# Gathered rows added between the last dense steps, in landing order, and a routing product moved behind a dense step

**Trace summary.** The page is one execution under the profiler, slowest core; times in us unless marked ns, Lnnn a source line. Parts: engine busy times, 40 slices in busy tenths (PEclk is TensorE's granted clock), DMA queues, the critical chain, the costliest instruction groups (busy, mean ns, idle before and its releaser), DMA issues.

```text
span 111.0 us, 1606 instructions
## 1 busy us (share of the span) xinstructions
PE 92.9 (84%) x493; PEld 69.7 (63%) x493; DVE 70.2 (63%) x158; ACT 53.9 (49%) x81; POOL 52.0 (47%) x79
## 2 busy tenths in 40 slices
PE   4990199999999995899999999999999999994000
PEld 1340244578797764588888888888888888894000
DVE  0258985929648889899999821784422402446991
ACT  1304991599589980278856754344444221223000
POOL 6882898299800055777338994200000027773000
PEclk9999656999999999999999999999999999999755
DMA  2769999999999403467996626722222026676154
GB/s 43 203 249 405 390 345 387 388 387 387 385 384 339 179 21 108 151 167 222 305 297 244 194 95 195 190 93 94 94 94 92 12 91 201 214 202 199 49 189 173
DMA packets 12087, 23.48 MB, mean 211 GB/s; under 512 B 1888, under 2 KB 2144, under 8 KB 12080
## 3 DMA queue, kind: packets, MB, share of 16 engines
q1 hardware_dynamic: 9584, 17.86, 44.0%
q0 software_dynamic: 1680, 5.51, 17.9%
q10 hardware_dynamic: 816, 0.02, 0.4%
HBM read 17.62 MB, written 5.77 MB: 211 GB/s over the span
## 4 chain that ended last, share of the span: by engine, by line
PE 65%; DVE 16%; issue 6%; DMA 6%; POOL 2%; SPq 1%; ACT 1%; DVEq 0%; POOLq 0%; ACTq 0%
PE ps_f L1000 32%; PE ps_f L977 8%; DMA x_sb<-in_x_dram 6%; PE ps_tr L964 5%; PE ps_a L977 5%; DVE x_sb L838 3%; PE ps_f L991 3%; PE ps_cols L977 2%; POOL x_sb L402 2%; PE ps_a L899 2%; PE ps_cols L887 2%; PE ps_g L921 1%; DVE x_sb L628 1%; DVE dev L632 1%; DVE oh L644 1%
## 5 line engine op out<-in xcount | busy, mean ns | idle before, releaser
L422 POOL DMA_INDIRECT xg<-xn_rows,idx x13 | 16.3, 1257 | 18.8 <-DVE idx L649 10.0
L428 POOL DMA_INDIRECT y_sb<-y_rows,y_pair x8 | 8.1, 1013 | 22.9 <-DMA y_rows<-r_sb 20.8
L658 DVE TENSOR_TENSOR xT_lo<-ps_tr,xT_hi 128x512 fp32r<-128x512 f32 x13 | 8.9, 687 | 13.6 <-ACT xT_hi L507 13.6
L653 DVE TENSOR_TENSOR w_lo<-w_raw,w_hi 128x1024 fp32r<-128x1024 f32 x14 | 16.8, 1235 | 0.0
L500 ACT ACTIVATE w_hi<-w_raw 128x1024 fp32r<-128x1024 f32 x16 | 16.2, 1047 | 0.0
L1000 PE MATMUL ps_f<-w_hi,xT_lo 128*128 (+1 forms) x52 | 15.2, 414 | 0.0
L507 ACT ACTIVATE xT_hi<-ps_tr 128x512 fp32r<-128x512 f32 x13 | 7.8, 599 | 14.2 <-PE ps_tr L964 14.2
L1000 PE MATMUL ps_f<-w_hi,xT_hi 128*128 (+1 forms) x52 | 14.1, 392 | 0.0
L1000 PE MATMUL ps_f<-w_lo,xT_hi 128*128 (+1 forms) x52 | 14.1, 392 | 0.0
L514 ACT ACTIVATE r_sb<-ps_f 128x512 f32<-128x512 f32 x13 | 7.8, 600 | 11.7 <-PE ps_f L1000 11.7
L867 PE MATMUL ps_g<-warm 128*128 128x512 bf16 x33 | 10.5, 465 | 1.4 <-POOL warm L346 1.4
(11 more groups left out here) (184 smaller groups left out, 169.8 us busy)
## 6 DMA issues: line engine op xcount, KB each, us to landing
w_raw<-in_L_ffn_W_e_dram SPq DMA_DIRECT2D x8, 1024.0 KB, 14.5
y_rows<-r_sb SPq DMA_DIRECT2D x13, 256.0 KB, 2.0
ctx_sb<-in_ctx_dram SPq DMA_DIRECT2D x8, 256.0 KB, 7.3
x_sb<-in_x_dram SPq DMA_DIRECT2D x4, 256.0 KB, 4.8
xn_rows<-dev SPq DMA_DIRECT2D x4, 256.0 KB, 2.7
out_dram<-x_sb SPq DMA_DIRECT2D x3, 256.0 KB, 2.0
bias<-in_L_ffn_b_e_dram SPq DMA_DIRECT2D x2, 256.0 KB, 9.3
y_rows<-zeros SPq DMA_DIRECT2D x1, 256.0 KB, 3.1
```

The lines of the kernel that those rows point to most:

```text
L422: pool.indirect_dma_start(out=xg[:, i % RING, :], out_offset=None, in_=xn_rows[:, :], in_offset=bass.IndirectOffsetOnAxis(ap=idx[:, i:i + ...
L428: pool.indirect_dma_start(out=y_sb[c][:, t, :], out_offset=None, in_=y_rows[0:rows, :], in_offset=bass.IndirectOffsetOnAxis(ap=y_pair[:, c ...
L653: dve.tensor_tensor(w_lo[:, e, KHALF[half], :], w_raw[:, e, KHALF[half], :], w_hi[:, e, KHALF[half], :].bitcast(F32), ALU.subtract).then_i ...
L658: dve.tensor_tensor(xT_lo[:, i % 2, :, :], ps_tr[i % 2][:, :].rearrange("p (k m) -> p k m", k=KC), xT_hi[:, i % 2, :, :].bitcast(F32), ALU ...
```

**Old kernel.**

| | before |
|---|---|
| median of 3 runs | 113.49 us |
| the profiled execution, its time | 112.77 us |
| the profiled execution, its span | 111.0 us |
| mean granted TensorE clock | 0.937 |
| PE busy | 92.9 us (84%) |
| DVE busy | 70.2 us (63%) |
| ACT busy | 53.9 us (49%) |
| POOL busy | 52.0 us (47%) |
| 13 gathers of `xg` (L422) on POOL, mean; longest | 1257 ns; 1812 ns |
| 8 gathers of `y_sb` (L428) on POOL, mean | 1013 ns |
| first gather of `y_sb` (L428), start | 90.82 us |
| dense bias of the third tile (L665), start | 98.47 us |

**Computes.**

```python
x = x + fake_quant(layernorm(x)) @ fake_quant(ctx)       # x: (2, 256, 512)
xn = layernorm(x)
logits = xn @ W_gate + b_gate                            # 8 experts
_, top_idx = jax.lax.top_k(logits, 2)
y_all = relu(einsum('bsd,edh->bseh', xn, W_e) + b_e)     # W_e: (8, 512, 512)
x = x + take_along_axis(y_all, top_idx[..., None], 2).mean(2)
```

**Change tried.** VectorE's closing sequence is written out step by step. The additions of gathered rows stand between the bias and accumulate steps of the last dense expert, the first set (`y_sb[0]`) ahead of the second. Each tile has a semaphore of its own (`x_at`) that orders its additions. In TensorE's program, `index_all()` stands behind the last four matmuls of the dense step of tile 3 (expert 0) instead of ahead of them.

```diff
-        y_added = sem("y_added")
+        x_at = [sem(f"x_at{t}") for t in range(T)]
...
-            def add_y(t, c, cols, done):
-                dve.tensor_tensor(x_sb[:, t, cols], x_sb[:, t, cols], y_sb[c][:, t, cols], ALU.add).then_inc(done, 1)
-
-            for t in range(T - 1):
-                add_bias(T + t, t, ps_last, 1)
-                if t:
-                    accumulate(T + t - 1, t - 1, acc_done)
-            for half in range(2):
+            def add_y(t, c, step, cols=slice(0, H), done=None):
+                dve.wait_ge(ld_y[t][c], 16)
+                if step:
+                    dve.wait_ge(x_at[t], step)
+                dve.tensor_tensor(x_sb[:, t, cols], x_sb[:, t, cols], y_sb[c][:, t, cols],
+                                  ALU.add).then_inc(done or x_at[t], 1)
+
+            def add_last(t, step, relus):
+                dve.wait_ge(dense_relu, T + relus)
+                dve.wait_ge(x_at[t], step)
+                dve.tensor_tensor(x_sb[:, t, :], x_sb[:, t, :], z_sb[:, t, :], ALU.add).then_inc(x_at[t], 1)
+
+            def add_bias_half(half):
                 dve.wait_ge(dense_done, 2 * T + half)
-                dve.wait_ge(acc_done, T)
                 dve.scalar_tensor_tensor(out=z_sb[:, T - 1, HALF[half]], in0=ps_half[half], scalar=rstd[:, T - 1:T],
                                          in1=bias[:, 1, HALF[half]], op0=ALU.mult, op1=ALU.add).then_inc(z_done, 1)
-            accumulate(2 * T - 2, T - 2, acc_done)
-            dve.wait_ge(dense_relu, 2 * T + 1)
-            dve.tensor_tensor(x_sb[:, T - 1, :], x_sb[:, T - 1, :], z_sb[:, T - 1, :], ALU.add).then_inc(acc_done, 1)
-            for t in range(T):
-                dve.wait_ge(ld_y[t][0], 16)
-                dve.wait_ge(acc_done, T + t + 1)
-                add_y(t, 0, slice(0, H), y_added)
-                dve.wait_ge(ld_y[t][1], 16)
-                dve.wait_ge(y_added, t + 1)
-                if t < T - 1:
-                    add_y(t, 1, slice(0, H), out_ready)
+
+            add_bias(T, 0, ps_last, 1)
+            dve.wait_ge(acc_done, T)
+            add_y(0, 0, 0)
+            add_bias(T + 1, 1, ps_last, 1)
+            add_last(0, 1, 1)
+            add_y(1, 0, 0)
+            add_last(1, 1, 2)
+            add_y(2, 0, 0)
+            add_bias(T + 2, 2, ps_last, 1)
+            add_y(3, 0, 0)
+            add_bias_half(0)
+            add_last(2, 1, 3)
+            add_y(0, 1, 2, done=out_ready)
+            add_bias_half(1)
+            add_y(1, 1, 2, done=out_ready)
+            add_last(3, 1, 5)
+            add_y(2, 1, 2, done=out_ready)
             for half in range(2):
-                add_y(T - 1, 1, HALF[half], out_ready)
+                add_y(3, 1, 2, HALF[half], out_ready)
...
             dense(2, 0, ps_first[2][:, :], between=(lambda: index(0), lambda: index(1)))
-            dense(3, 0, ps_first[3][:, :], between=(lambda: None, index_all))
+            dense(3, 0, ps_first[3][:, :])
+            index_all()
             keep_warm(2, ps_tr[1])
```

**Outcome.** The kernel now needs 2.8% less time.

The changed kernel took 109.38 us (median of 5 runs, 108.59 to 110.97) beside 113.31 us for the kernel before (5 runs), a ratio of 0.9717 with a 95% interval of 0.9657 to 0.9776: about 3.2 us less. The ratio leaves out executions in which the chip was in a slower state, so it is not the quotient of the two medians. Two later series of the same kernel gave 0.9702 (0.9608 to 0.9796) and 0.9676 (0.957 to 0.9783).

A forecast was written before the change was run, and what follows sets the result against it. The prediction took TensorE to set the time up to the last matmul and VectorE behind it. Gains of 3.0 us at the end and 0.6 us at the product sum to 3.6: 109.9 us from 113.49, range 109.0 to 111.2.

The forecast's parts named there:

- the gather's last landing (103.7): At the kernel's end: the eighth gather lands at 103.7, before VectorE reaches its addition at 104.9, so no wait.
- VectorE's own chain: From the third dense bias (99.1 instead of 98.5) VectorE works back to back, 6.4 to 6.6 us, ending near 105.7.
- the term of 3.0 us: Behind the last matmul: additions drawn into VectorE's waits let it end near 105.7 instead of 108.75, 3.0 us less.
- The product: Block lists' product waited 1.13 us for VectorE; moved, TensorE gains up to 1.1 us, of which about 0.6 survives.
- the one idle time counted: VectorE's 0.37 us idle before the first low part, claimed as all by which it can follow TensorE's gain.
- The way to slower: Busy VectorE stretches all eight GpSimd gathers from 1.01 to 1.81 us, time about 115.0 us; called unlikely, slower chance 0.01.
- The sum: Whole kernel: 3.0 us off the end plus 0.6 us from the product, 3.6 us less than 113.49 us.

The follow-up runs named there:

- profile with the 107.7 us span: Third profile of the whole change, rerun unaltered against the kernel before: 109.87 us (4 runs), ratio 0.9676; the profiled execution took 109.69 us.

**Why the prediction was right on the time, and what was wrong in it.**

**The measured outcome.** The kernel became about 3.2 us faster (109.38 us from 113.31, ratio 0.9717) mainly because four of VectorE's nine additions of gathered rows now run in its waits ahead of the last matmul's end, and two more stand ahead of its last accumulate step. VectorE ended 7.45 us behind the last matmul before and 4.83 to 5.19 us in three profiles of the change. With the new order alone the kernel took 109.98 us beside 113.18; with the moved product alone 112.37.

**Who sets the end: right for before, wrong for after.** Before, nine additions ran from 103.01 to 108.75 with no wait for data. The prediction held that the gather's last landing (103.7) would come before its addition (104.9). That step failed. In every profile of the change VectorE waited for it, 0.47, 1.15 and 1.29 us. With the last of the eight gathers left out, VectorE ended 3.89 us behind the last matmul, so 0.94 to 1.30 us of what the new order frees are lost to that landing.

**Why the last gather lands late.** It landed 2.4 us behind the last matmul before and 4.05 to 4.41 us behind it after. In the profile with the 107.7 us span the difference of 2.0 us has three parts: the first gather started 0.64 us later against the last matmul (9.84 us ahead of it, 10.48 before), the eight starts were spread over 9.69 in place of 9.22 us, and the last one took 4.53 in place of 3.64 us. The third part is the change's own doing: tile 0 is finished early, its store starts at 101.11, and it is in flight together with the last gather. In four profiles with output stores in flight the last gather took 4.04 to 4.70 us, in four without (or with one for its last 0.2 us) 3.56 to 3.68. With one wait more, which holds the output stores back until the last gather has landed, it took 3.6 us and VectorE had no wait; that the gathers began 0.6 to 0.8 us sooner in that run helped too. The Trainium skill, DMA: Bandwidth & Descriptors, section "Issuing engines are not separate DMA queues", says that transfers started by different engines run on the same 16 DMA engines and interleave there; the trace agrees, in both directions: the gather went from 3.64 to 4.53 us, the three first output stores from a median of 2.0 to one of 3.4 us. The first two parts are not pinned on the change. The first gather waits for the store of the twelfth block, which took 2.63 us here and 2.0 before. It also took 2.0 in two kernels that have the change's code up to there (the second set's additions moved to the end, the output stores held back), and there the first gather stood 10.49 us ahead of the last matmul; with the product moved alone the store took 2.56 and the gather stood 9.92 us ahead. The store was slow in just those profiles where a 16 KB instruction transfer began within 0.3 us of its issue; no run tested that link.

**VectorE's own chain: over-priced.** The prediction let VectorE fall behind TensorE only at the third dense bias. It did so at the second, 0.1 to 0.3 us, as it waited 1.47 to 1.63 us for the first gather to land; the third started 2.0 to 2.1 us ahead of the last matmul's end and not 2.2, a small miss. The larger miss is the price of the chain behind it. The prediction took 0.68 us for each full addition and let VectorE end 4.4 us behind the last matmul; the run with the last gather left out measured 3.89, with 5.92 us from the third dense bias to the end in place of 6.6. The 0.68 is the length of one instruction. In the new order neighbours near the end work on different tiles, and full additions start 0.60 to 0.61 us apart (99.80, 100.40 and 102.05, 102.66); in the old order the second addition of a tile had to wait for the first, and their starts lay 0.79 us apart (103.01 and 103.80 in the chain of waits). The Trainium skill, VectorE: DVE Perf Modes, section "The DRAIN you can't avoid", says that the next instruction does not start until the pipeline is empty, and that one which is not held starts earlier. The trace agrees with the latter: independent additions of 0.68 us start 0.60 apart. So the term of 3.0 us held two errors of opposite sign, and that they nearly cancelled is luck. VectorE's work alone would have given 3.56 us (7.45 less 3.89), the landing took back about 0.9 to 1.3, and 2.3 to 2.6 us were left.

**The product: right, a little small.** The prediction had TensorE gain up to 1.1 us at the moved block lists' product and keep about 0.6, as far as VectorE's low parts can follow. Predicted 0.6 us, measured 0.77 in the trace and 0.6 in the times (ratio 0.9945, interval 0.9884 to 1.0005). The mechanism was as told. TensorE had gained 1.01 us by the first block (6.31 us from the first index copy to the first block's bias matmul, 7.32 before) and lost about 0.25 at the fourth block's low part. The term mis-sized is how far VectorE could follow: that low part came 0.56 us earlier against the first index copy (17.76 in place of 18.32), not the 0.37 of the one idle time counted.

**The way to slower did not come.** The prediction's rival was that a busier VectorE stretches all eight gathers on GpSimd to 1.81 us. They took 1.01 us each but for two or three of 1.08 to 1.43. A stretched one is in the profile with only the product moved too (1.34), where VectorE has its old order, so the busier VectorE is not shown to be its cause.

**The sum.** 3.6 us were forecast. The profile with the 107.7 us span shows 0.78 and 2.28 us, together 3.1, and 0.3 at the head that belongs to neither part; the three series of times gave 3.2 to 3.7. The forecast was 109.9 us and the measured median 109.38; single runs of the changed kernel lie 2.4 us apart, so the half microsecond between them carries no cause.

**What to carry to other kernels.**

When work is moved off the end, ask which transfer lands last and what else will be in flight at that moment: results finished earlier are stored earlier, and here those stores slowed the gather that the end then waited for. Holding them back freed that gather and gained nothing in time, as they then stood behind VectorE's end. Price a chain of VectorE instructions by the distance of their starts, and look whether neighbours wait for each other; putting independent tiles side by side was worth 0.19 us for each pair here. A wait removed from one engine is worth only what the engine that feeds it can follow: find the next place where the two meet and read the slack there.

**What the runs showed of the hardware that was not expected.**

Two additions of 128x512 fp32 of which the second depends on the first started 0.79 us apart, independent ones 0.60 to 0.61, though both lasted 0.68 to 0.69 us by the profile. A store of 256 KB took 2.0 us with no gather in flight, 2.0 to 2.5 us when the output stores crowded together, and 3.4 us (median of three) beside a gather in flight. The store of the twelfth block, of the same size, took 2.0 us in three profiles and 2.6 to 3.1 us in the six where a 16 KB instruction transfer began close to its issue; nine profiles show the two together, and no run tested whether one causes the other. The head of the kernel, which no edit touched, varied by 2.4 us between profiles (first index copy from 37.45 to 39.82), more than most of the effects looked for, so that single spans could be compared only stage by stage. In the two profiles with the granted clock at 0.95 and 0.96 in the head it came at 37.45 and 38.09, in the seven with 0.91 at 38.38 to 39.82.
